# Four gathered tiles of a graph layer fetched row by row from SyncE's queue

**Profile.** How to read it: one execution, slowest core, us unless ns; L and a number is a source line. 1 busy time by engine, 2 the same in 40 slices (tenths; PEclk the granted TensorE clock), 3 DMA queues, 4 the chain that set the end, 5 groups by cost and what they waited for, 6 DMA issues and landing times. The chain is left out here.

```text
span 1259.3 us, 22174 instructions
## 1 busy us (share of the span) xinstructions
PE 1058.0 (84%) x5367; PEld 793.1 (63%) x5367; DVE 876.8 (70%) x2351; ACT 567.2 (45%) x1525; POOL 854.8 (68%) x885
## 2 busy tenths in 40 slices
PE   0249878787878878784688999999999999999998
PEld 0137545454555545452456888888888888888877
DVE  7718644444454444432789999999999999999972
ACT  4100111111111111113365777777777777777763
POOL 2577777777777777773777777767767767767700
PEclk9769987878878787888788999999999999999999
DMA  8473564545455454544987787877787787887610
GB/s 250 130 223 100 159 175 135 158 133 157 143 146 151 137 157 133 158 140 154 310 255 227 241 249 231 242 251 233 242 252 231 239 255 233 237 252 238 209 31 26
DMA packets 119150, 240.01 MB, mean 191 GB/s; under 512 B 22306, under 2 KB 69059, under 8 KB 119032
## 3 DMA queue, kind: packets, MB, share of 16 engines
q0 software_dynamic: 53504, 164.28, 44.6%
q1 hardware_dynamic: 65528, 74.31, 18.6%
HBM read 213.32 MB, written 25.19 MB: 189 GB/s over the span
## 5 line engine op out<-in xcount | busy, mean ns | idle before, releaser
L566 POOL DMA_INDIRECT gather_region<-kv_tab,src_e x416 | 430.8, 1036 | 184.3 <-issue 113.3
L536 POOL DMA_INDIRECT gather_region<-h_tab,src_e x416 | 399.0, 959 | 135.7 <-issue 85.9
L1645 PE MATMUL ps<-gather_region,wide_region 128*128 128x256 f32 x832 | 270.6, 472 | 88.1 <-DMA gather_region<-h_tab,src_e 85.2
L1645 PEld LDWEIGHTS ps<-gather_region,wide_region 128*128 128x128 f32 x832 | 184.3, 235 | 168.1 <-issue 142.2
L1857 PE MATMUL ps<-wide_region,slot_region 128*128 128x264 f32 x832 | 209.0, 398 | 3.5 <-ACT slot_region L680 1.3
L1782 PE MATMUL ps<-final_region,slot_region 128*128 x1248 | 173.2, 283 | 25.4 <-DMA final_region<-q_tab 13.7
L1857 PEld LDWEIGHTS ps<-wide_region,slot_region 128*128 128x128 f32 x832 | 152.0, 192 | 33.0 <-issue 9.2
L1782 PEld LDWEIGHTS ps<-final_region,slot_region 128*128 128x128 bf16 x1248 | 122.1, 99 | 63.2 <-issue 34.8
L1231 DVE TENSOR_TENSOR wide_region<-gather_region,ps 128x512 f32<-128x512 f32 x208 | 138.8, 676 | 19.9 <-PE ps L1782 13.0
L1238 DVE TENSOR_REDUCE logits<-wide_region 128x16 f32<-128x512 f32 x208 | 137.2, 669 | 1.0
L676 ACT ACTIVATE wide_region<-iota_j,loc_e 128x128 f32<-128x128 f32 x416 | 132.2, 396 | 0.0
(11 more groups left out here) (293 smaller groups left out, 1246.2 us busy)
## 6 DMA issues: line engine op xcount, KB each, us to landing
final_region<-q_tab SPq DMA_DIRECT2D x78, 192.0 KB, 4.2
final_region<-loc_lin SPq DMA_DIRECT2D x104, 128.0 KB, 5.0
gather_region<-h_tab,src_e POOLq DMA_INDIRECT x416, 2.8
gather_region<-kv_tab,src_e POOLq DMA_INDIRECT x416, 4.2
ux_tab<-slot_region SPq DMA_DIRECT2D x25, 256.0 KB, 2.8
slot_region<-ux_tab SPq DMA_DIRECT2D x25, 256.0 KB, 5.1
kv_tab<-slot_region SPq DMA_DIRECT2D x25, 224.0 KB
q_tab<-slot_region SPq DMA_DIRECT2D x25, 192.0 KB, 2.8
```

The source lines that it names most:

```text
L536: pool.indirect_dma_start(G0[:, par * CT + j, :], None, h0_tab, bass.IndirectOffsetOnAxis(src_e[:, t:t + 1], 0)).then_inc(landed[(par * CT ...
L566: pool.indirect_dma_start(KV[:, par * CT + j, :], None, kv_tab, bass.IndirectOffsetOnAxis(src_e[:, t:t + 1], 0)).then_inc(landed[(par * CT ...
L1645: mm(one(sums_a(par), r[t]), A0[:, par, j, :], G0[:, par * CT + j, :], start=False, stop=True, skip_group_check=True).then_inc(S["l0_mm"], 1)
```

**Timings so far.**

| | before |
|---|---|
| median of the runs | 1261.45 us |
| profiled execution, its own time | 1261.08 us |
| its span | 1259.3 us |
| PE busy | 1058.0 us (84%) |
| DVE busy | 876.8 us (70%) |
| ACT busy | 567.2 us (45%) |
| POOL busy | 854.8 us (68%), 416 gathers of layer 0 for 399.0 us, 416 of layer 1 for 430.8 us |
| granted TensorE clock, 200 to 500 us | 0.83 |
| granted TensorE clock, 700 to 1250 us | 1.00 |
| DMA queue of SyncE (hardware_dynamic) | 65528 packets, 74.31 MB, 18.6% of 16 engines |

**Reference program.**

```python
h = jnp.maximum(_layernorm(x, axis=-1), 0.0)
# layer 0: out[dst] += (h @ W)[src] * edge_weight, + b
support = h @ W
msgs = support[src] * edge_weight[:, None]
x = x + jax.ops.segment_sum(msgs, dst, num_segments=3125) + b
h = jnp.maximum(_layernorm(x, axis=-1), 0.0)
# layer 1: attention over the same edges, then a feed-forward block with two layer norms
q, k, v = h @ Wq + bq, h @ Wk + bk, h @ Wv + bv        # 8 heads of 32
alpha = segment_softmax(sum(q[dst] * k[src], head) / sqrt(32), dst)
sa = segment_sum(v[src] * alpha, dst) + h @ Wskip + bskip
y = _layer_norm(h + sa @ Wo + bo, g1, be1)
x = x + _layer_norm(y + relu(y @ W1 + b1) @ W2 + b2, g2, be2)
```

**Change tried.** The last tile of chunks 8, 13, 18 and 24 is no longer gathered by GpSimd. Its 128 source numbers are brought into one row of SBUF: four matmuls against a column of the identity, then a copy to integers (`SRCX`). SyncE loads eight numbers at a time into registers and issues one DMA for each row, 1 KB from `h0_tab` into one partition of a buffer `GX` (two places, in a region that is idle at that time). The 512 rows are one stream, 24 rows ahead of each `store_slot(k)`. TensorE waits for a tile's 128 fetches by a semaphore of its own. The counts that TensorE and VectorE wait for on the pair semaphores are lowered for the missing gathers. SyncE now waits for the numbers before its loop over the slots, and TensorE in chunk 1 for `m_ready` and in chunk 2 for `b1_ready`.

```diff
+    XROWS = 24
+    XC = [-(-P * n // XROWS) + 2 for n in range(1, 5)]
@@
+        at = [0]
+        SRCX = carve(FIN, at, [TG * P], i32)
+        GX = carve(FIN, at, [2, D])
@@
-        LANDED_A = 32 * (C // 2)
+        def landed_a(c, pair):
+            x = [k for k in XC if k % 2 == c % 2 and k <= c] if pair == CT // 2 - 1 else []
+            return 32 * (c // 2 + 1) - 16 * len(x)
@@ SyncE
+            row_regs = [sp.alloc_register(f"sp_row{k}") for k in range(8)]
+
+            def fetch_rows(part):
+                for r in range(XROWS * part, min(XROWS * (part + 1), P * len(XC)), 8):
+                    n = r // P
+                    if r % P == 0:
+                        sp.wait_ge(x_in[0], 16 + 16 * P * n)
+                        ge(sp, S["l0_mm"], CT * (XC[n - 2] + 1) if n > 1 else 0)
+                    sp.load(row_regs, SRCX[0:1, r:r + 8])
+                    for i in range(8):
+                        q(GX[r % P + i:r % P + i + 1, n % 2, :],
+                          h0_tab[bass.ds(sp.snap(row_regs[i], min_val=0, max_val=N - 1), 1), :]
+                          ).then_inc(x_in[0], 16)
+
+            sp.wait_ge(S["b1_ready"], 2)
+            sp.wait_ge(S["masks_ready"], 1)
             for k in range(NC):
+                fetch_rows(k)
                 store_slot(k)
@@ GpSimd
                     t = CT * c + j
+                    if j == CT - 1 and c in XC:
+                        continue
                     ge(pool, S["l0_mm"], t - 2 * CT + 1)
@@ VectorE
                 V.tensor_tensor(b1n[:, :], bank(4)[:, 0:FK], b1c[:, :], ALU.add).then_inc(S["b1_ready"], 1)
+                V.tensor_copy(SRCX[0:1, 0:len(XC) * P], bank(5)[0:1, 0:len(XC) * P]).then_inc(S["b1_ready"], 1)
@@
-                dve.wait_ge(landed[par * CT // 2 + u], LANDED_A + 32 * (c // 2 + 1))
+                dve.wait_ge(landed[par * CT // 2 + u], landed_a(C - 2 + par, u) + 32 * (c // 2 + 1))
@@ TensorE
-                        pe.wait_ge(landed[(par * CT + j) // 2], 32 * (c // 2 + 1))
-                    mm(one(sums_a(par), r[t]), A0[:, par, j, :], G0[:, par * CT + j, :], start=False, stop=True,
+                        pe.wait_ge(landed[(par * CT + j) // 2], landed_a(c, j // 2))
+                    rows = G0[:, par * CT + j, :]
+                    if j == CT - 1 and c in XC:
+                        pe.wait_ge(x_in[0], 16 + 16 * P * (XC.index(c) + 1))
+                        rows = GX[:, XC.index(c) % 2, :]
+                    mm(one(sums_a(par), r[t]), A0[:, par, j, :], rows, start=False, stop=True,
@@ bias_up (chunk 1)
                 pe.wait_ge(S["final_in"], 32)
+                pe.wait_ge(S["m_ready"], 5)
+                for n, c in enumerate(XC):
+                    t = CT * c + CT - 1
+                    mm(bank(5)[0:1, n * P:(n + 1) * P], ident[0:TP, t % TP:t % TP + 1],
+                       E3[0:TP, t // TP, 1:1 + P, 1], start=True, stop=True)
@@
                 if k == 0:
                     pe.wait_ge(S["m_ready"], 5)
+                    pe.wait_ge(S["b1_ready"], 2)
```

More of the change, by code:

```diff
@@ L140, in gnn_two_layers @@
         assert at[0] <= S4
+        at = [0]
+        SRCX = carve(FIN, at, [TG * P], i32)
+        GX = carve(FIN, at, [2, D])
+        assert len(XC) <= TG
         at = [0]
```

**Forecast.** GpSimd's gathers were taken to bound layer 0: four fewer save 5.0 us, four small matmuls cost about 1 us, leaving 4 to 5 us, about 1257 us. Predicted 1257.5 us, range 1253 to 1279.

**Effect.** Change in run time: -0.27%.

| | before | after |
|---|---|---|
| median | 1261.45 us (15 runs) | 1257.67 us (15 runs) |
| span of the profiled execution | 1259.3 us | 1256.0 us |
| GpSimd's gathers of layer 0 | 416 | 412 |
| start of the last gather of layer 0 | 567.58 us | 563.73 us |
| start of the first gather of layer 1 | 586.87 us | 581.97 us |

The ratio of the times is 0.9973, 95% interval 0.9965 to 0.9981: 3.4 us faster, 2.4 to 4.4. That is clear of zero and under half a per cent. The medians above lie 3.8 us apart; 3.4 us is what the ratio gives. The first gather of layer 0 starts at 42.4 us of the span before and at 42.3 us after.

What follows compares the result with a forecast made beforehand.

Steps and rivals of the forecast that it cites:

- SyncE's room: Per layer 0 chunk, SyncE's 14.4 us wait for VectorE takes 24 row fetches and three register loads, 11 to 16 us.
- Main cause: GpSimd's gathers bound layer 0 at 1.26 us a tile; four fewer save 5.0 us, as TensorE has idle time.
- The loss of about 1 us: Four small matmuls in chunk 1, while TensorE works off a backlog, cost about 1 us of the gain.
- The way to the slower side: SyncE overruns 1 to 2 us per chunk, 22 to 44 us over 22 parts; about 1275 us; chance of slower 0.32.

**Why the prediction was right.**

The forecast was 1257.5 us and under half a per cent; the kernel took 1257.67 us where it took 1261.45 us before. The mechanism of the gain and SyncE's room were right; that the sum met the time so closely is partly luck, as one of its terms, a loss of about 1 us, had the right size for a wrong reason.

- **Main cause: right, and shown.** In layer 0 GpSimd's stream of gathers sets the pace, at 1.25 to 1.26 us a tile, while TensorE idles 60 to 64 us in 320 for its rows. Four tiles fewer are worth 4 x 1.26 = 5.0 us; in the trace each moves the stream 1.1 to 1.4 us ahead. With the row fetches kept and all 416 gathers put back the kernel took 1263.5 us (ratio 1.0014); with the four gathers left out and nothing fetched in their place 1257.63 us; with 24 left out 1232.38 us, which is 1.26 us for each of the 20 more.
- **The loss of about 1 us: the size was right by luck, the mechanism wrong.** The forecast put it on four small matmuls at a time when TensorE works off a backlog. GpSimd did not wait for them: its idle time before each gather there stayed 0.30 us. What cost 1.0 us was one gather of 2.54 us in place of 0.95, while VectorE scaled the up-projection weights. The new work moved these scalings by 1 us; before, the two gathers beside them took 1.03 and 1.25 us. With the two scalings of the weights left out, and all the rest of the change in place, no gather there was longer than 1.00 us, though the copy of the row numbers still lay beside one of them. So the scalings are needed for the long gather. That their shift by 1 us is what made it so long is argued from the two positions; no run varied it. In this kernel a scaling of 1024 fp32 columns takes 0.73 us, 0.71 ns a column, and the long gather ends 0.70 us after the group of scalings does, in four of the five profiles that have it. Overlap alone does not decide: the held gather had started 0.05 us ahead of the scalings, with 24 gathers left out even 0.59 us, while before the change one that had started 0.17 us ahead took 1.03 us. The Trainium skill, "SBUF — State Buffer", section "Who interferes with whom", says that an operation like `tensor_scalar` can run in a mode that takes a port pair shared with GpSimd for the whole instruction, and that GpSimd then stands still; under "SBUF: two separate sides" it adds that GpSimd cannot write the descriptors of its transfers meanwhile. The trace agrees in that the gather near 108 us is long only with the scalings (2.54 us against 0.94 us). The Trainium skill, "SBUF — State Buffer", section "A bandwidth-pool intuition that's wrong (but worth ruling out)", has the block last until about 0.115 us after VectorE's end; here the gather ended 0.70 us after it, in which the rest of the gather's own work may lie. That this port is the mechanism no run here shows.
- **SyncE's room: right, near the middle of the estimate.** 24 rows with their loads were put at 11 to 16 us in a wait of 14.4 us; they take 13.0 us (0.43 us from row to row, 0.78 us for a load of eight registers), and 1.5 us of waiting are left per chunk. The estimate worked because it came from distances from start to start and not from the durations of the transfers, which would have given 24 x 0.23 = 5.5 us. "DMA: Bandwidth & Descriptors" of the Trainium skill, in "Latency and other measured facts", puts the floor of a register load from a tensor at about 600 ns; the 64 loads here took 689 to 1116 ns, so the trace agrees.
- **The way to the slower side: its mechanism was mispriced.** The forecast held that an overrun of SyncE of 1 to 2 us per chunk would add up to 22 to 44 us, exhaust buffers worth some 15 us and give about 1275 us. With 32 rows fetched per chunk in place of 24, SyncE needed 21.4 us where 20.1 were there and its stores were up to 36 us later than with 24; TensorE stood up to 21.1 us at a time for rows; and the kernel took 1258.84 us, practically the same ratio to before (0.9972 against 0.9973). What was missed is that GpSimd, the engine that bounds, waits for a matmul of 32 tiles ago only, two chunks of 20 us, and so never waited more than 0.3 us from 134 to 560 us. TensorE paid the delay back out of its idle 4 us per chunk and with matmuls of 426 ns in place of 473. So the upper bound of 1279 us and the chance of 0.32 for slower were too cautious. A lateness beyond 36 us was not run.
- **From layer 0 to the end.** In the two profiles layer 1 starts its gathers 4.9 us earlier and the kernel ends 3.3 us earlier. The time from the first gather of layer 1 to the first store of the output was 130.0 us before and 131.8 after. In all four profiles with row fetches it lies between 131.8 and 132.9 us (with the gathers put back 132.3, with 32 rows per chunk 132.9, without the two scalings 131.8), and in all three without them between 130.0 and 130.6 (with no row fetched 130.1, with 24 gathers left out 130.6). So a cost of the fetches of 1 to 2 us in this opening is not excluded. The times do not show one: without fetches the kernel took 1257.63 us, with them 1257.67, though each of these profiles is a single execution and the one without fetches was the fastest of its six. This stays open. Over 15 runs each the gain is 3.4 us (2.4 to 4.4), which holds the 3.85 us seen at the last gather of layer 0.

**What to carry to other kernels.**

When one engine's stream sets the pace of a stage, the gain of moving work off it is the number of instructions times their full distance from start to start, as long as the others idle more than that; the cost of the engine that takes the work is counted the same way, and it hides as long as it fits the wait found in the profile. Lateness of a helper was harmless here as long as it stayed within the run-ahead of the engine that bounds; the engine that waits paid it back. When small work is added ahead of existing instructions, look at what these now coincide with: here a gather that met VectorE's scalings cost 1.0 of 5.0 us.

**What the runs showed that was not expected.**

- A gather by GpSimd took 2.34 to 2.55 us in place of 0.95 in each of the five profiles with the new preparation and the scalings of 128x1024 fp32 numbers on VectorE, and 0.94 us where these were left out. One more gather took 2.98 us, beside an unbroken group of 128x128 operations on VectorE that in the other profiles lay beside gathers of 0.94 to 1.06 us.
- A fetch of one row of 1 KB by a register's number keeps SyncE's queue for 0.228 us and is followed by the next after 0.43 us; a load of eight registers takes 0.78 us.
- With 32 rows fetched per chunk TensorE waited 68.2 us for late rows in four places and 18.1 us for late slots without any measurable effect on the time; its matmuls were shorter afterwards, 426 ns against 473 on average, at nearly the same granted clock.
